# Padded contraction tails, unsplit fp32 products in layer 0 and signs applied to the rotation, in a four-layer transformer kernel

**Trace summary.** The page is one execution under the profiler, slowest core; times in us unless marked ns, Lnnn a source line. Parts: engine busy times, 40 slices in busy tenths (PEclk is TensorE's granted clock), DMA queues, the critical chain, the costliest instruction groups (busy, mean ns, idle before and its releaser), DMA issues. The chain is left out here.

```text
span 332.8 us, 8771 instructions; the slowest of 8 cores (323.9 to 332.8 us)
## 1 busy us (share of the span) xinstructions
PE 311.8 (94%) x3537; PEld 262.0 (79%) x3537; DVE 204.4 (61%) x761; ACT 159.8 (48%) x362; POOL 78.2 (24%) x104
## 2 busy tenths in 40 slices
PE   6899999999999899999999989999988988999994
PEld 6365984989877677798869878887887776999994
DVE  3657847546897898586947784553665486333611
ACT  1413473514345446515143764565484636934831
POOL 3231439206217521332004000203203020020000
PEclk9997897755999999999999999997999999999999
DMA  6855433202000000000179100000000000000000
GB/s 117 194 183 129 119 105 84 81 0 60 8 2 3 3 2 1 3 2 2 45 193 286 42 2 2 2 0 2 4 0 2 2 2 2 0 3 2 18 3 18
DMA packets 9993, 14.37 MB, mean 43 GB/s; under 512 B 2418, under 2 KB 6349, under 8 KB 9824
## 3 DMA queue, kind: packets, MB, share of 16 engines
q1 hardware_dynamic: 9136, 13.49, 14.7%
q10 hardware_dynamic: 816, 0.32, 0.6%
HBM read 13.49 MB, written 0.31 MB: 41 GB/s over the span
## 5 line engine op out<-in xcount | busy, mean ns | idle before, releaser
L1829 PE MATMUL p_S<-s_warm 128*128 128x128 bf16 x1028 | 80.9, 237 | 2.0 <-POOL s_warm L981 1.0
L1829 PEld LDWEIGHTS p_S<-s_warm 128*128 128x128 bf16 x1028 | 69.9, 107 | 11.1 <-issue 5.2
L1501 DVE TENSOR_REDUCE s_MX<-p_S 128x4 f32<-128x512 f32 x48 | 30.4, 683 | 6.4 <-PE p_S L1883 6.0
L1965 PE MATMUL p_B<-s_pC,s_H 128*128 128x144 f32 (+1 forms) x240 | 31.7, 288 | 0.1
L1829 PE MATMUL p_B<-s_warm 128*128 128x128 bf16 x320 | 25.9, 233 | 6.2 <-DVE s_SC L1793 1.8
L1229 ACT ACTIVATE s_H<-p_B,s_pC 128x256 f32<-128x256 f32 (+1 forms) x49 | 22.7, 474 | 17.3 <-PE p_B L1814 16.9
L1965 PEld LDWEIGHTS p_B<-s_pC,s_H 128*128 128x128 f32 (+1 forms) x240 | 30.1, 190 | 0.5 <-ACT s_H L1229 0.3
L1179 ACT ACTIVATE s_Pm<-p_S 128x1024 f32<-128x1024 f32 x24 | 23.8, 1023 | 7.9 <-PE p_S L1911 7.8
L1829 PEld LDWEIGHTS p_B<-s_warm 128*128 128x128 bf16 x320 | 20.3, 104 | 9.2 <-DVE s_SC L1793 2.1
L1054 POOL TENSOR_TENSOR s_IS<-s_RC,s_halfp 64x6 f32<-64x6 f32 (+1 forms) x16 | 16.6, 1036 | 40.9 <-DVE s_RC L1708 40.7
L1019 POOL TENSOR_TENSOR s_s<-s_s,s_half 128x32 f32<-128x32 f32 x4 | 21.7, 5434 | 7.7 <-DVE s_s L1469 7.7
(11 more groups left out here) (293 smaller groups left out, 656.5 us busy)
## 6 DMA issues: line engine op xcount, KB each, us to landing
s_pC<-in_rotw SPq DMA_DIRECT2D x8, 256.0 KB, 3.5
s_SG<-in_main SPq DMA_DIRECT2D x6, 288.5 KB, 4.4
s_GATE<-gates SPq DMA_DIRECT2D x3, 576.0 KB, 4.8
s_pC<-in_pack SPq DMA_DIRECT2D x1, 1450.0 KB, 8.0
s_SGS<-in_mains SPq DMA_DIRECT2D x6, 180.3 KB, 5.5
s_pC<-in_mod SPq DMA_DIRECT2D x2, 432.0 KB
s_pC<-in_pack SPq DMA_DIRECT2D x2, 362.5 KB, 7.5
s_pC<-in_rott SPq DMA_DIRECT2D x8, 64.0 KB, 3.9
```

Of the source, the lines that this page charges most:

```text
L1501: e.tensor_reduce(MX[n % 2][:, 4 * q:4 * q + 4], bank["s1", (n, q // 2)][:, 512 * (q % 2):512 * (q % 2) + 512].rearrange("p (h k) -> p h k ...
L1829: e.matmul(bk[:, 0:128], warm[:, :], warm[:, :], start=True, stop=True)
L1965: ins = e.matmul(bk[:, 256 * i2:256 * i2 + C], hb[0:n, c, 128 * t:128 * t + 128], w2[l][0:n, 5 * x + c, :], start=(c == 0), stop=(c == 4))
```

**Old kernel.**

- time, median of 3 runs: 334.29 us (333.47 to 335.39)
- the profiled execution, its time: 334.58 us
- span of its slowest core: 332.8 us (all cores 323.9 to 332.8)
- TensorE busy: 311.8 us (94%), 3537 matmuls
- of that, dummy products (L1829): 80.9 + 25.9 us, 1348 matmuls
- VectorE busy: 204.4 us (61%)
- ScalarE busy: 159.8 us (48%)
- GpSimd busy: 78.2 us (24%)

**Reference program.**

```python
# layers 0 and 2 (layer 3: the same with top-2 of 4 experts in place of one MLP)
mod = silu(c) @ w_mod + b_mod                      # shift, scale, gate, twice
xn = ln(x) * (1 + sc_msa) + sh_msa
q, k, v = split(xn @ w_qkv + b_qkv)                # layer 0: q and k are normalised per head
o = softmax(q k^T / 3) v                           # 16 heads of 9
x = x + g_msa * (o @ w_proj + b_proj)
x = x + g_mlp * (gelu((ln(x) * (1 + sc_mlp) + sh_mlp) @ w1 + b1) @ w2 + b2)
# layer 1
U, _ = qr(P)                                       # P is 144 x 64
R = expm(skew(silu(cond) @ W.T + b))               # 64 x 64 for each batch row
z = x @ U
x = x + (z @ R - z) @ U.T
```

**Change tried.** Padded tails, plain layer 0, signs on the rotation, other places.

- Tail operands that had 16 or 17 rows (condition, modulation, projection, U2 and the projected x) are made 80 rows tall; GpSimd fills the eight weight buffers with zeros at the start, and their loads wait for that.
- Layer 0's qkv and up products take plain fp32 operands (two matmuls, 128 and 80 rows) from unsplit weights that are loaded directly; the staging (`wd`, `wl`, `wt`) and splitting (`xs`, `mxs`) steps of layer 0 go. The buffers FA and FM of modulated activations become two each, and layer 2 has its own split up-weights.
- The signs of the QR no longer enter PW. U is made without them as soon as the last panel of Q is there; the sign vector is made as one row (SN), its outer product with itself is a matmul (`fh`), and VectorE multiplies that into the rotations HS.
- ZT becomes two buffers, so that the projections of both pairs can precede the rotation.
- ScalarE's zero fill of QK reads a constant made by GpSimd in place of the loaded identity, ahead of the condition's activations.
- The constants of the planner (priorities, clock model, dummy products) are others.

```diff
-for l_, part_, width_ in ((0, "q", 432), (0, "f", FCOLS[0]), (2, "q", 432), (2, "f", FCOLS[2]), (3, "q", 432),
-                          (3, "f", FCOLS[3])):
-    step_ = 144 if (l_, part_) == (0, "q") else SGC
-    PIECES += [(l_, part_, c, min(step_, width_ - c)) for c in range(0, width_, step_)]
+for l_, part_, width_ in ((2, "q", 432), (2, "f", FCOLS[2]), (3, "q", 432), (3, "f", FCOLS[3])):
+    PIECES += [(l_, part_, c, min(SGC, width_ - c)) for c in range(0, width_, SGC)]
...
-CHAIN = "fo", "fw", "fd", "fk", "fx", "fz", "ft", "fu", "fi", "fn", "fs"
-RESERVED = {"dve": 300}
-
-
-
-WINDOW, SLOW_BELOW, FAST_ABOVE, SHARE = 3413.33, 0.335, 0.773, 0.0
-FLOOR, MOST = 0.583, 8
-
-
-
-HUM = 55, -131
+CHAIN = "fo", "fw", "fd", "fk", "fx", "fz", "ft", "fu", "fi", "fn", "fs", "fh"
+RESERVED = {"dve": 180}
+
+
+
+WINDOW, SLOW_BELOW, FAST_ABOVE, SHARE = 3413.33, 0.326, 0.701, 0.0
+FLOOR, MOST = 0.548, 6
+
+
+
+HUM = 55, -399
 AWAKE = 1000
-HUMP = -7
...
-FIRST = -50.0
-FSTEP = 4.42
-ROT = -0.85
-E1 = -11.97
-W2 = 20.0
-W3 = 96.84
-SQ = -31.92
-LATE = 110.0
-AGE = 600
-BASE3 = 143.33
+FIRST = -47.92
+FSTEP = 2.99
+ROT = 5.03
+E1 = -11.3
+W2 = 23.58
+W3 = 126.11
+SQ = -30.56
+LATE = 117.35
+AGE = 527
+BASE3 = 147.01
 PAIR = 2
-MLP2 = 2
-MLP3 = 6
-MOE = 6
+MLP2 = 7
+MLP3 = 10
+MOE = 7
 TWIN = 1
-START = {"switch": 0.477, "lend": -0.24}
+START = {"switch": -0.454, "lend": -0.240}
 def order():
...
-    for k, stage in enumerate(("fs", "pu")):
+    put(FIRST + FSTEP * NP - 0.4, "pu")
+    for k, stage in enumerate(("fs", "fh")):
...
-            packP[l] = (sb(f"pP1{l}", [128, C]), sb(f"pP2{l}", [17, C]))
+            packP[l] = (sb(f"pP1{l}", [128, C]), sb(f"pP2{l}", [80, C]))
...
-        sT1, sT2 = sb("sT1", [128, B]), sb("sT2", [17, B])
+        sT1, sT2 = sb("sT1", [128, B]), sb("sT2", [80, B])
...
-        U1, U2, UT = sb("U1", [128, 128]), sb("U2", [16, 128]), sb("UT", [128, C])
+        U1, U2, UT = sb("U1", [128, 128]), sb("U2", [80, 128]), sb("UT", [128, C])
...
-        QOT, PW, SN, I3 = sb("QOT", [64, C]), sb("PW", [64, 2, D]), sb("SN", [64, D]), sb("I3", [64, D])
-        WE = packC[3][:, 2048:2912], sb("WM2", [17, 864])
-        ZT, WZ = (sb(f"ZW{i}", [128, 128 * G])[:, :] for i in range(2))
+        QOT, PW, SN, I15 = sb("QOT", [64, C]), sb("PW", [64, 2, D]), sb("SN", [65, 2 * D]), sb("I15", [64, D])
+        WE = packC[3][:, 2048:2912], sb("WM2", [80, 864])[:, :]
+        ZT, WZ = (sb("ZT", [128, 128 * G])[:, :], packC[3][:, 1024:1280]), sb("WZ", [128, 128 * G])[:, :]
...
-        WF[0], WQ[0] = split_tiles("WF", 0, FCOLS[0]), split_tiles("WQ", 0, 432)
-        WF[2], WQ[2] = WF[0], split_tiles("WQ", 2, 432)
+        WQ[0] = sb("WQ0", [128, 432]), packC[2][0:80, 0:432]
+        WF[0] = packC[3][:, 1280:1280 + FF], B2[0:80, :, :].rearrange("p x c -> p (x c)")
+        WF[2], WQ[2] = split_tiles("WF", 2, FCOLS[2]), split_tiles("WQ", 2, 432)
...
-        FA = (sb("FA1", [128, 256]), sb("FA2", [80, 256]))
-        FM = (sb("FM1", [128, 128 * G]), sb("FM2", [80, 128 * G]))
-
-        RX = [(RW1[r][:, 0:128 * G], RW1[r][0:16, 128 * G:256 * G]) for r in range(NG)]
+        FAS = [(sb(f"FA1{i}", [128, 256]), sb(f"FA2{i}", [80, 256])) for i in range(2)]
+        FMS = [(sb(f"FM1{i}", [128, 128 * G]), sb(f"FM2{i}", [80, 128 * G])) for i in range(2)]
+
...
+        tails = [WM[0][1][:, 0:864], WM[1][1], packP[0][1][:, :], WQ[0][1], WF[0][1], packP[2][1][:, :], packP[3][1][:, :], U2[:, :]]
+        CLEAR = {"mod0": 1, "mod2": 2, "mod3": 2, "proj0": 3, "wq0": 4, "wf0": 5, "proj2": 6, "proj3": 7, "u2": 8}
...
+                        if l == 0:
+                            e.dma_start(WQ[0][0][:], a["main0"][0:128, 0:432]).then_inc(SEM["d_wq0"], 16)
+                            w.wait_ge("z_tail", CLEAR["wq0"])
+                            e.dma_start(WQ[0][1][0:17, :], a["mains0"][0:17, 0:432]).then_inc(SEM["d_wq0"], 16)
...
-            e.memset(warm[:], 0.5).then_inc(SEM["z_warm"], 1)
+            e.memset(warm[:], 0.5).then_inc(SEM["z_pool"], 1)
             e.memset(halfp[:], 0.5).then_inc(SEM["z_pool"], 1)
+            for t in tails[0:5]:
+                e.memset(t, 0.0).then_inc(SEM["z_tail"], 1)
...
+            w.wait_ge("z_pool", 2)
+            for k in range(NQK):
+                e.mul(QK[k][:].bitcast(F32), halfp[:, 0:1].to_broadcast([128, 2 * KAT + 18]), 0.0).then_inc(SEM["z_misc"], 1)
...
-                    w.wait_ge(*at("ef", 0))
                     if r:
-                        w.wait_ge(*at("rr", r - 1))
-                    e.copy(ZT, bank["ru", i][:, 0:128 * G]).then_inc(SEM["rz"], 1)
+                        w.wait_ge(*at("e1", 7))
...
                 elif stage == "fs":
+                    w.wait_ge(*at("fr", NP, W - 1))
+                    e.tensor_scalar(SN[64:65, :].rearrange("p (a b) -> p a b", a=2), PH[64:65, W:W + D].unsqueeze(1).to_broadcast([1, 2, D]),
+                                    0.0, 0.5, ALU.is_ge, ALU.subtract).then_inc(SEM["fsn"], 1)
+                elif stage == "fh":
+                    w.wait_ge("pq", 2)
+                    w.wait_ge(*at("ef", 0))
                     w.wait_ge(*at("pqw"))
-                    w.wait_ge("pq", 2)
-                    e.tensor_scalar(SN[:, :], bank["fs", i][0:64, 0:D], 0.0, 0.5, ALU.is_ge, ALU.subtract).then_inc(SEM["pqw"], 1)
-                    w.wait_ge("pqw", 2)
-                    e.tensor_tensor(PW[:, :, :], PW[:, :, :], SN[:, :].unsqueeze(1).to_broadcast([64, 2, D]), ALU.mult).then_inc(SEM["pqw"], 1)
+                    e.scalar_tensor_tensor(HS[:, :, :], bank["fh", i][:, 0:D].unsqueeze(1).to_broadcast([128, NPAIR, D]), 4.0, HS[:, :, :],
+                                           ALU.mult, ALU.mult).then_inc(SEM["pqh"], 1)
                 elif stage == "pq":
                     w.wait_ge(*at("pq"))
                     w.wait_ge("d_late", 48)
-                    e.tensor_tensor(PW[:, :, :], bank["pq", i][0:64, 0:64].unsqueeze(1).to_broadcast([64, 2, D]),
-                                    I3[:, :].unsqueeze(1).to_broadcast([64, 2, D]), ALU.subtract).then_inc(SEM["pqw"], 1)
+                    e.scalar_tensor_tensor(PW[:, :, :], bank["pq", i][0:64, 0:64].unsqueeze(1).to_broadcast([64, 2, D]), 0.5,
+                                           I15[:, :].unsqueeze(1).to_broadcast([64, 2, D]), ALU.mult, ALU.subtract).then_inc(SEM["pqw"], 1)
                 elif stage == "e3":
...
+            def mm_plain(o, X_, W_, m, n, swap):
+                for j in range(2):
+                    x, y = X_[j][:, m], W_[j][:, n]
+                    r = e.matmul(o, x if swap else y, y if swap else x, start=(j == 0), stop=(j == 1))
+                return r
...
-                    e.matmul(bk[0:B, 0:432], sT2[:, :], wm[1][:, c], start=False, stop=True).then_inc(SEM["mod_mm"], 1)
+                    e.matmul(bk[0:B, 0:432], sT2[:, :], wm[1][0:80, c], start=False, stop=True).then_inc(SEM["mod_mm"], 1)
...
+                    if l == 0:
+                        w.wait_ge(*at("xe1a", n))
+                        w.wait_ge(*at("xe2", n))
+                        w.wait_ge(*at("wc", 1))
+                        mm_plain(bk[:, 0:432], FAS[u % 2], WQ[0], slice(128 * k, 128 * k + 128), slice(0, 432), True).then_inc(SEM["qkv"], 1)
+                        continue
...
-                    e.matmul(bk[:, 0:C], OCT[n % 2][0:17, 128:256], wp[l][1], start=False, stop=True).then_inc(SEM["pj"], 1)
+                    e.matmul(bk[:, 0:C], OCT[n % 2][0:80, 128:256], wp[l][1], start=False, stop=True).then_inc(SEM["pj"], 1)
...
+                        mm_plain(bk[0:n, 0:128 * G], FMS[m % 2], WF[0], slice(0, 128 * G), slice(lo, lo + n), False).then_inc(SEM["up"], 1)
...
-                    e.matmul(bk[:, 0:128 * G], U2[0:16, :], RX[r][1][:, :], start=False, stop=True).then_inc(SEM["ru"], 1)
+                    e.matmul(bk[:, 0:128 * G], U2[:, :], RX[r][1][:, :], start=False, stop=True).then_inc(SEM["ru"], 1)
...
                     w.wait_ge(*at("rz", r))
-                    w.wait_ge(*at("ef", 0))
+                    w.wait_ge("pqh", 1)
                     for k in range(G):
                         b = G * r + k
                         q = slice(64 * (b % 2), 64 * (b % 2) + 64)
-                        ins = e.matmul(bk[q, 128 * k:128 * k + 128], HS[q, b // 2, :], ZT[q, 128 * k:128 * k + 128], start=True, stop=True)
+                        ins = e.matmul(bk[q, 128 * k:128 * k + 128], HS[q, b // 2, :], ZT[r][q, 128 * k:128 * k + 128], start=True, stop=True)
...
-                elif stage == "fs":
-                    bk = take(stage, i)
-                    w.wait_ge(*at("fr", NP, W - 1))
-                    w.wait_ge(*at("pqt"))
-                    e.matmul(bk[0:64, 0:D], ONE[64:65, :], PH[64:65, W:W + D], start=True, stop=True).then_inc(SEM["pq"], 1)
+                elif stage == "fh":
+                    bk = take(stage, i)
+                    w.wait_ge("fsn", 1)
+                    w.wait_ge("pq", 1)
```

(72 more changed lines are left out.)

89 lines of the change are left out of this document (50 added, 39 removed), and 2 rows, old and new, of the table gsc.

**Estimate beforehand.** The prediction took layer 1's QR, a serial chain on VectorE, to bound the stretch touched, not TensorE. From 334.3 us it subtracted 4.5 (short end), 3 (chain) and 2.3 (clock) for 324.5 us, range 317.5 to 332.

**Outcome.** New time over old: 0.9528, so faster.

The changed kernel takes 319.27 us (median of 4 runs, 318.15 to 320.15) against 334.84 us, a ratio of 0.9528 (95% interval 0.9468 to 0.9588): 15.6 us less, where 9.8 us less were forecast. The time lies in the forecast range of 317.5 to 332 us. The slowest core's span fell from 332.8 to 316.4 us.

A forecast was written before the change was run, and what follows sets the result against it.

The forecast's parts named there:

- The short end behind the last QR step: Between last QR reflection and layer 2: all but the signs ready beforehand, rotation 3.7 us sooner, 4.5 us counted for layer 2.
- the second pair of batch rows coming with the first: At layer 2's start: the second pair, which shared one buffer, comes with the first; part of the 4.5 us.
- VectorE relieved between QR steps: QR chain of layer 1: layer 0's splitting passes leave VectorE and two hops leave each path to a product; 3 us.
- The weight passes: VectorE's splitting of layer 0's weights: leaves VectorE, about as much as the 3.4 us of activation passes.
- the two hops: Layer 0's paths to its products: two hops leave each path without splitting; counted within the chain's 3 us.
- Clock recovered: TensorE before the QR's end: taller tails keep the granted clock up, worth perhaps 2 to 3 us of the chain.
- Layers 2 and 3 shift as they are: Behind layer 2's first statistics: layers 2 and 3 only move with its start, no gain of their own forecast.
- Plain products only replace dummies: TensorE in layer 0: plain products take at most 18 us in place of split ones; nearly all replaces dummy products.
- The forecast's way to a slower kernel: Replanned order, plain products at half clock: 9 us before the chain's own products outweigh 4.5 us, giving 338.8 us; slower 0.08.

**Why the prediction was right, and which of its steps missed.**

The main cause: the chain through layer 0 and the QR into layer 2 became shorter, and layers 2 and 3 behind it. Here the QR's end is the start of its last step, and a median core is the median of the eight cores in one execution. On the slowest core the QR ended 7.05 us earlier (165.54 to 158.49), layer 2 began 4.5 us sooner behind it (8.9 to 4.4 us; 8.9 on seven cores and 9.7 on one before, 4.4 on all after), and layers 2 and 3 took 4.9 us less (155.1 to 150.2). That is 16.4 us of span to rounding; the time fell by 15.6 us, to 319.3 us. On the median core the QR's end moved by 8.6 us (161.9 to 153.3). About half of the gain needs the planner's new constants: with the old ones the changed program took 327.5 us.

The forecast was 9.8 us, and the time lies in its range partly by luck: 4.9 us of span came from layers 2 and 3, where nothing was forecast, and the QR's earlier end came by other ways than the two that were forecast for it.

- **The short end behind the last QR step, forecast at 4.5 us: right in size.** With U made without its signs, only the signs, an outer product and one multiplication stand between the last reflection and the rotation: 2.0 us in place of 5.4. Layer 2 begins 4.5 us earlier in relation to the QR. The forecast had 3.7 us up to the rotation, where 3.4 came, and the rest from the second pair of batch rows coming with the first. That missed: the second pair's statistics came 5.4 us after the first pair's, where before it was 3.1. Its MLP was added to x only at 159.32 us, and its projection started at 163.51. The rest came between the rotation and the first statistics, 2.4 us in place of 3.5.
- **VectorE relieved between QR steps, forecast at 3 us: the wrong path.** On the slowest core the other work of VectorE inside the QR's eliminations is 22.3 us before and 21.4 us after, and the eliminations take 82.0 and 84.1 us (82.2 and 81.2 us on the median core): other steps moved into the gaps. With the splitting of layer 0's activations put back they took 78.2 us on the median core and the QR ended even 1.7 us earlier (151.6 us), yet the kernel took 327.5 us. The weight passes, the other half of this term, were not put back by any run. The activation passes sat on layer 0's own path, where the forecast names the two hops but prices them for the QR's chain: from the modulated rows of its second group to the first up product it was 4.2 us with them and 0.2 us without. In the kernel before, that path was done at 164.33 us, 1.2 us ahead of the last QR step; the wait would have counted once the QR ended at 158.5 us. With the passes put back the up products came 5.9 us after the modulation, and layer 2's statistics 12.9 us after the QR in place of 4.4.
- **Clock recovered, forecast at 2 to 3 us: a part of the gain is likely, its size open.** Call 150 us times (1 - granted clock) over the first 150 us the clock lost. It fell from 17.9 to 12.8 us on the median core and from 16.4 to 13.9 us in the mean of the cores, but on the slowest core the clock was 0.89 before and 0.87 after, and its QR ended 7.05 us earlier all the same. Within one program the QR's end goes with it: with the splitting of layer 0's activations put back, core 0 at a mean clock of 0.942 ended the QR at 160.1 us and core 1 at 0.967 at 151.4. Over the cores of ten programs the slope within a program is 0.8 us of QR for 1 us lost, from 0.3 in the kernel before to 1.3. By that slope the clock is worth about 2 us by the means and 4 by the medians, an estimate that takes the correlation for the cause. The taller tails that were to bring it are not shown to do so: with modulation, projection and projection of x short again, in the same order, the median core lost 0.9 us more clock, within the spread of the cores. More comes with the planner's constants, which with the program unchanged made 6.0 us of difference in clock lost and 6.0 us at the QR's end.
- **The start of the QR, not forecast.** ScalarE fills QK before the condition arrives, VectorE's order is no longer held up by it, and the QR's first copy comes 1.8 us earlier on the median core (12.1 to 10.3 us). No run shows that this reaches the QR's end: with the QR's own priorities of before, the first copy came at 6.9 us and the QR ended at 161.1. On the slowest core the first copy came 2.0 us earlier and the eliminations took 2.1 us longer, so the stretches between the eliminations, with TensorE's products in them, lost 7.2 us. How much of that is order and how much clock stays open.
- **"Layers 2 and 3 shift as they are": missed, by 4.9 us.** With modulation, projection and projection of x over 16 or 17 rows again they took 151.9 us in place of 150.2, 1.7 us more. Of that 1.5 us is the projection: a 17-row product behind a 128-row one takes 0.19 us longer than an 80-row one, eight times. With all old constants they took 152.9 us, so the constants bring 2.6 us; with only the clock model and the dummy-product constants of before it was 152.4, so most of the 2.6 us hangs on those.
- **Plain products only replace dummies: nearly right.** Forecast at no more than 18 us, layer 0's plain products kept TensorE busy for 18.7 us on the slowest core, where the split ones took 10.2; the dummy products fell from 1348 to 1227, from 106.8 to 94.3 us. But the up products of the second group, on layer 0's own path, took 4.6 us in place of 3.2. Half of the qkv products ran at half clock on the slowest core, at 0.93 us a matmul where it is 0.53 at full clock. The forecast's way to a slower kernel, plain products at half clock in front of the QR, came in full in a run: with 17-row tails in them the clock stood at 0.50 from 32 to 48 us and the kernel took 342.7 us. The 80 rows are what makes the plain products affordable.
- **The constants, taken as neutral, are half of the gain.** The changed program with the old constants took 327.5 us, 7.4 us less than before; the new constants bring the other 8.2 us. On the old program they cost 10 us (345.3 us).

No run takes the short end, the new QK fill or the plain products away by itself; these are read from the timelines.

On the clock: with 17-row tails in layer 0's plain products TensorE was busy 16.00 of 16 us from 32 to 48 us and was granted 0.50, the 1.2 GHz level; with 80 rows it was busy as long and granted 0.93 on the same core. In both kernels the clock had fallen before, at 23.7 and 23.0 us, after TensorE had been busy 16.00 of 16 us from 8 us on (by the profile, which models the ends of matmuls); with 80 rows it returned at 33.2 us, with 17 at 74.9. The Trainium skill, "TensorE: Matmul & The Clock Gate", section "HAM oscillation — how this bites in real kernels", lays a falling clock to gaps in which TensorE is idle. Here the trace has no idle time between 8 us and the fall, nor in the stretch from 32 to 48 us, so the measurement decides: gaps are not all that counts, and the rows of the products mattered for the clock's return.

On the projection in layer 2: the 17-row product started 0.39 us after its 128-row partner, the 80-row one 0.30 us, in the same order of work, and the pair took 0.90 and 0.71 us. The Trainium skill, "TensorEngine Tiling (Array Packing)", section "Key Properties", says that changing the tiling mode drains TensorE; by that rule the short tail, if it runs in another mode than the full product ahead of it, pays a drain that the padded one does not. The trace fits that, with 0.19 us for the pair, but shows no drain as such.

**What to carry to other kernels.**

A pass that is taken off a busy engine is worth what the path waits for it, not its length: look from the producer's end to the consumer's start (4.2 us here for two passes of 0.42 us) and ask which path that wait is on, and whether that path is the one that ends last. A tail of 17 rows cost more here than one of 80, by 0.19 us behind a full product and by 23.4 us of time where the granted clock stayed at half; measure it with the order of work frozen. Where a planner orders the steps, run the new program with the old constants and the old program with the new ones, or half of the gain is put down to the wrong edit.

**What the runs showed of the hardware that was not expected.**

TensorE ran at half clock while busy without a gap, and the rows of its products decided how long. With 17-row tails in layer 0's long products the clock was 0.50 on all eight cores from 32 to 48 us, the median core lost 33.3 us of clock in the first 150 us (150 us times one minus the granted clock) against 12.8 us with 80 rows, and the kernel took 23.4 us longer, for a change of row counts alone. The granted clock also differs between cores that run the same program in the same execution, and a core's time goes with it: 317.3 us at 0.967 and 326.0 us at 0.942.
